# Work between an attention layer and an expert layer reordered; most low-part subtractions on GpSimd

## The chip, the cores and the metric

The kernel runs on one core of a Trainium2 chip. The metric is the device time of one execution in microseconds; the median of three runs is given. One further execution was profiled, and all rows below come from it.

## What is computed

Two transformer layers act on 2048 tokens of width 128. This case is about the end of the first layer's cross-attention and its mixture of experts:

```python
x = x + xattn0(layernorm(x), ctx)       # 8 heads of 128, context of 2048 rows of 96
t = layernorm(x)
scores = softmax(t @ gate_w.T)          # 16 experts in 4 groups
# the 2 groups with the highest maximum stay; of their experts the best 4 give the weights c
h1, h3 = t @ w1[e], t @ w3[e]           # every expert e, width 64
y = sum_e c[e] * ((silu(h1) * h3) @ w2[e])
z = (silu(t @ ws1) * (t @ ws3)) @ ws2   # shared expert, width 128
x = x + y + z
x = x + xattn1(layernorm(x), ctx)       # 16 heads of 8, 64 context rows for each of 32 batches
x = x + ternary_ffn(layernorm(x))
```

All is done in full. A product is formed from operands split in a rounded high part and a low part (value minus high part): three matmuls, high x high, high x low, low x high.

## The kernel before

The tokens stand in four chunks of 512. Each engine has its own hand-written instruction order, and semaphores are the only link between them, so the order of each list is what this case is about.

**Attention.** A block is one head and one chunk: 8 heads x 4 chunks = 32 blocks, 0 to 31; the last head's are 28 to 31. A block passes over 8 pairs of key tiles (`s`). For each, TensorE makes the scores of two pairs ahead and the values of this one, ScalarE takes two exponentials (a rounded and a full one), and the low part is their difference, `p_low`: GpSimd makes it for pairs 0 and 1, DVE for the others. TensorE waits for it before the values. When a block is done, `o_copy` and eight matmuls (L1507, the head's output) follow, and DVE adds the result to `x` (`add_head`). In blocks 29 to 31 DVE also takes the statistics of the chunk before (`ln_stats`: four row statistics, four aggregates, the variance L845), GpSimd raises the variance to -1/2 (`inverse_root`), DVE centres the rows (`ln_scale`, L859), TensorE turns them (`ln_turn`), ScalarE and DVE split them (`ln_high`, `ln_low`).

**Routing.** `gates` makes the logits in PSUM bank 7 (two small matmuls for each of 16 token tiles); DVE goes through `route_logits`, `route_groups`, `route_top` and `route_coefs`, with an exponential between the first two; TensorE turns the coefficients (`coefs_turn`) and ScalarE copies them out (`coefs_out`). It is done in three parts: part 0 is chunks 0 and 1, part 1 is chunk 2, part 2 is chunk 3. For parts 0 and 1 the exponential is ScalarE's (`route_exp`); for part 2 it is a power of e on GpSimd (L513), since ScalarE then has the function of the gate loaded.

**Expert layer.** 36 units: 4 chunks x 9 feature tiles of 128 (FT = 9), eight of two experts each, the ninth the shared expert. In its step `u` TensorE does `hidden(u)` (six matmuls), `coefs(u)` (one, which spreads the coefficients; none for the ninth tile), and y(u - 2), the three matmuls of `moe_y`. ScalarE does the gate `silu(u)`, then the rounded copy of unit u - 1 (`moe_high`). DVE multiplies (`moe_act`, two products with an operand in PSUM), and the difference of the product and its rounded copy is low(u): on GpSimd for u = 1, 4, 7, ... 34 (12 of them, L518), on DVE for the others (L1088). y(u) waits for low(u).

**Work placed between units.** `V_AT` says after which y TensorE makes a value step (`values_rows`, 16 small matmuls for four batches of the second attention); ScalarE copies each out in two halves (`v_copy`) into `V1`, which GpSimd has zeroed, and the next step waits for the copy. After a chunk's ninth unit the sum is copied out, turned back (`turn_back`) and added to `x` by DVE (`add_back`, L1094, with `ln_stats` right behind), and the rows are centred two units later.

Of the kernel before, what the change touches and what calls it, by code (L numbers as in the profile page):

```python
# [6 lines left out]
P = 128  # L7
# [7 lines left out]
def two_layer_xattn_ffn(nc: bass.Bass, t, out):  # L15
# [15 lines left out]
    M = N // B  # L31
# [23 lines left out]
    with stack:  # L55
# [25 lines left out]
        eps_ln = sb("eps_ln", [P, 1])  # L81
        scratch = sb("scratch", [P, 1])
# [78 lines left out]
        euler = sba("euler", [P, TC, E])  # L161
# [61 lines left out]
        kT_done, kT_copied, k0_masked, k_masked, v_zero, v_done, v_copied = sems("kv1", "k k_copied k0_masked k_masked v_zeroed v v_copied")  # L223
# [53 lines left out]
        LN2_LAST, GATES_LAST, COEF_LAST = 4, 6, 19  # L277
        V_AT = (7, 8, 9, 10, 15, 16, 17, 18)

        def low_by_pool(u):  # L280

            return u % 3 == 1 and u < U - 1
# [94 lines left out]
        def _(pool):  # L377
# [97 lines left out]
            def pool_body(h, weights=None, first=False, last=False):  # L475
                for qb in range(NC):
# [6 lines left out]
                    if last and qb == 0:  # L483
                        for c in range(4):
                            pool.memset(pick[:, :, E + c:E + c + 1], -1.0 - c)
                        pool.memset(euler[:], math.e)
# [19 lines left out]
            for u in range(U):  # L506
                if u == 2:
                    inverse_root(2, NC - 1)
                    pool.wait_ge(p_free, CREDIT + NI * PAIRS)
                    pool.memset(V1[:], 0.0).then_inc(v_zero, 1)  # L510
                if u == GATES_LAST + 1:
                    pool.wait_ge(sh_done, 3)
                    pool.tensor_tensor(prob[:, 0:TC, :], euler[:], logit[:, 0:TC, :], ALU.pow).then_inc(ex_done, 1)  # L513
                if u >= LN3_AT + 1 and (u - LN3_AT - 1) % FT == 0:
                    inverse_root(3, (u - LN3_AT - 1) // FT)
# [38 lines left out]
        def _(act):  # L554
# [92 lines left out]
            def act_body(h, last=False, first=False):  # L647
                for qb in range(NC):
                    i = h * NC + qb
                    more = not (last and qb == NC - 1)  # L650
                    for s in range(PAIRS):
                        if s < 6 or more:
                            exps(*((i, s + 2) if s < 6 else (i + 1, s - 6)))
                        if not more and s in (2, 6):
                            route_exp(s // 6)
# [13 lines left out]
            def v_copy(r):  # L669
# [3 lines left out]
                copy(v[0:M, :, 0, :], o[0:M, :, 0, :])  # L673
                copy(v[M:2 * M, :, 1, :], o[M:2 * M, :, 1, :]).then_inc(v_copied, 1)
# [19 lines left out]
            for u in range(U + 4):  # L694
                if 2 <= u < U:
                    silu(u)
                if u == 3:
                    coefs_out(2)
                if u == LN2_LAST + 1:
                    ln_high(2, NC - 1)  # L700
                if u - 1 in V_AT:
                    if u - 1 == V_AT[0]:
                        act.wait_ge(v_zero, 1)
                    v_copy(V_AT.index(u - 1))
                if u == COEF_LAST + 1:
                    coefs_out(3)
                if 1 <= u <= U:
# [120 lines left out]
        def _(dve):  # L828
# [179 lines left out]
            def dve_body(h, last=False, first=False):  # L1008
                for qb in range(NC):
                    i = h * NC + qb  # L1010
                    more = not (last and qb == NC - 1)
                    for s in range(PAIRS):
# [31 lines left out]
                        if last and qb and s == 4:  # L1044
                            ln_low(2, qb - 1)
                        if not more and s == 2:
                            route_logits(0)
                        if not more and s == 3:
                            route_groups(0)
                        if not more and s == 4:  # L1050
                            route_top(0)
# [3 lines left out]
                        if not more and s == PAIRS - 2:  # L1055
                            route_logits(1)
                            route_groups(1)
# [690 lines left out]
```

## Time and profile before

| | before |
|---|---|
| median of 3 runs | 1218.43 us (1218.27 to 1218.44) |
| profiled execution | 1217.78 us, of which the span is 1215.8 |
| TensorE busy | 1138.1 us (94%) |
| DVE busy | 878.6 us (72%) |
| ScalarE busy | 681.8 us (56%) |
| GpSimd busy | 315.4 us (26%) |
| chain that ended last | TensorE 80%, DVE 13%, ScalarE 2%, GpSimd 2% |

Attention fills the span up to about 947 us, the expert layer the stretch from there to about 1064, the second layer the rest. A row of a timeline gives the start, the length and the engine of an operation, its line, what it writes and reads, and in brackets the idle time before it and what ended that.

### The profile page before, as it was taken

The page shows a single profiled execution, that of the slowest core. Times are in us where ns is not written, and L with a number is a line of the kernel's source. Part 1 is how long each engine was busy: PE and PEld are TensorE (multiplying, and loading weights), DVE is VectorE, ACT ScalarE, POOL GpSimd, SP SyncE. Part 2 cuts the span into 40 slices and gives each one's busy share as a digit, 9 for nine tenths or more (in the row PEclk, how much of TensorE's full clock was granted, in tenths as well). Part 3 has the DMA queues.
Part 4 walks back from the last instruction along what each step waited for, and adds up shares of the span by engine and source line. Part 5 has one row for each costly group of instructions (what it writes and reads, how often), then busy time and mean ns, then how long its engine had stood idle before and what let it go on. Part 6 is the DMA issues. An engine that isn't in the chain of part 4 may idle for free.

```text
span 1215.8 us, 16010 instructions
## 1 busy us (share of the span) xinstructions
PE 1138.1 (94%) x5356; PEld 845.1 (70%) x5356; DVE 878.6 (72%) x1565; ACT 681.8 (56%) x840; POOL 315.4 (26%) x206
## 2 busy tenths in 40 slices
PE   5899999999999999999999999999999889968867
PEld 3667777777777777777777777777777667745546
DVE  5777776666777777776666777777777856878878
ACT  3455555666555565565665565565556435455655
POOL 5532221332111111111122111112112242265531
PEclk9999999999999999999999999999999989978888
DMA  6000000000000000000000000000000000000001
GB/s 168 20 20 20 3 9 2 1 1 0 0 0 0 0 0 0 0 0 0 0 0 0 0 0 0 0 0 1 1 1 1 1 1 1 1 1 1 1 1 35
DMA packets 8973, 8.75 MB, mean 7 GB/s; under 512 B 3011, under 2 KB 7686, under 8 KB 8838
## 3 DMA queue, kind: packets, MB, share of 16 engines
q1 hardware_dynamic: 4758, 6.40, 1.7%
q10 hardware_dynamic: 4176, 1.84, 0.6%
q8 instruction: 23, 0.38, 0.1%
q14 instruction: 16, 0.13, 0.0%
HBM read 7.19 MB, written 1.05 MB: 7 GB/s over the span
## 4 chain that ended last, share of the span: by engine, by line
PE 80%; DVE 13%; ACT 2%; issue 2%; POOL 2%; DMA 1%; DVEq 0%; ACTq 0%; POOLq 0%
PE ps L1237 21%; PE ps L1239 20%; PE ps L1238 20%; PE ps L1265 10%; PE ps L1507 2%; DVE max_part L898 2%; DVE p_lo L913 2%; DVE gmax L1137 1%; PE ps L1244 1%; DVE gsum L1144 1%; DVE x_centred L859 1%; POOL prob L513 1%; DVE tile_stats L840 1%; DMA ctxT<-in_ctxT_dram 1%; PE ps L1271 1%
## 5 line engine op out<-in xcount | busy, mean ns | idle before, releaser
L595 ACT ACTIVATE p_hi<-ps 128x1024 fp32r<-128x1024 f32 x256 | 262.7, 1026 | 367.9 <-PE ps L1239 367.9
L898 DVE TENSOR_REDUCE max_part<-ps 128x1 f32<-128x512 f32 x512 | 337.4, 685 | 86.1 <-PE ps L1265 85.9
L472 POOL TENSOR_TENSOR p_lo<-p_full,p_hi 128x1024 fp32r<-128x1024 f32 x64 | 152.1, 2398 | 685.5 <-ACT p_full L601 685.5
L601 ACT ACTIVATE p_full<-ps 128x1024 f32<-128x1024 f32 x256 | 260.9, 1019 | 0.0
L913 DVE TENSOR_TENSOR p_lo<-p_full,p_hi 128x1024 fp32r<-128x1024 f32 x192 | 240.5, 1253 | 3.3 <-ACT p_full L601 2.2
L1265 PE MATMUL ps<-ctxT_hi,q_hi 96*128 96x512 f32 x512 | 206.5, 413 | 9.7 <-DVE max_part L898 9.1
L1237 PE MATMUL ps<-p_hi,ctx_hi 128*97 128x512 f32 x512 | 205.2, 401 | 2.9 <-DVE p_lo L913 2.0
L1237 PE MATMUL ps<-q_hi,ctxT_hi 100*128 100x512 f32 x512 | 206.1, 403 | 0.9 <-DVE q_hi L908 0.9
L1239 PE MATMUL ps<-q_hi,ctxT_lo 100*128 100x512 f32 x512 | 202.4, 395 | 0.0
L1239 PE MATMUL ps<-p_hi,ctx_lo 128*97 128x512 f32 x512 | 202.1, 395 | 0.0
L1238 PE MATMUL ps<-q_lo,ctxT_hi 100*128 100x512 f32 x512 | 202.1, 395 | 0.0
L1238 PE MATMUL ps<-p_lo,ctx_hi 128*97 128x512 f32 x512 | 201.8, 394 | 0.0
L1265 PEld LDWEIGHTS ps<-ctxT_hi,q_hi 96*128 96x128 f32 x512 | 97.2, 190 | 55.1 <-DVE max_part L898 31.0
L919 DVE RECIPROCAL recip_den<-ps 128x4 f32<-128x4 f32 x32 | 5.9, 183 | 164.3 <-PE ps L1507 164.3
L1237 PEld LDWEIGHTS ps<-q_hi,ctxT_hi 100*128 100x128 f32 x512 | 97.0, 189 | 24.0 <-DVE q_hi L908 1.2
L1237 PEld LDWEIGHTS ps<-p_hi,ctx_hi 128*97 128x97 f32 x512 | 83.5, 163 | 41.8 <-DVE p_lo L913 9.0
L1238 PEld LDWEIGHTS ps<-q_lo,ctxT_hi 100*128 100x128 f32 x512 | 97.5, 190 | 21.2
L1239 PEld LDWEIGHTS ps<-q_hi,ctxT_lo 100*128 100x128 f32 x512 | 96.2, 188 | 22.5
L1239 PEld LDWEIGHTS ps<-p_hi,ctx_lo 128*97 128x97 f32 x512 | 83.2, 163 | 35.5
L1238 PEld LDWEIGHTS ps<-p_lo,ctx_hi 128*97 128x97 f32 x512 | 84.2, 164 | 31.1
L645 ACT ACTIVATE act_gate<-ps 128x512 f32<-128x512 f32 x36 | 21.5, 598 | 58.0 <-PE ps L1239 57.9
L1088 DVE TENSOR_TENSOR act_lo<-act_full,act_hi 128x512 fp32r<-128x512 f32 x48 | 33.5, 700 | 9.9 <-ACT act_hi L556 9.4
(245 smaller groups left out, 1284.8 us busy)
## 6 DMA issues: line engine op xcount, KB each, us to landing
weight_stage<-in_w_dram SPq DMA_DIRECT2D x3, 576.0 KB, 3.4
x_tok<-in_x_dram ACTq DMA_DIRECT2D x4, 256.0 KB, 6.4
out_dram<-x_tok SPq DMA_DIRECT2D x4, 256.0 KB, 2.3
ctx_k<-in_ctx_dram ACTq DMA_DIRECT2D x1, 768.0 KB, 15.2
ctxT<-in_ctxT_dram SPq DMA_DIRECT2D x1, 768.0 KB, 9.4
wq0T<-in_wq_dram SPq DMA_DIRECT2D x1, 512.0 KB, 4.0
wo<-in_wo_dram SPq DMA_DIRECT2D x1, 512.0 KB, 11.2
wk0T<-in_wk_dram SPq DMA_DIRECT2D x1, 384.0 KB, 5.4
```

Source lines behind the costliest of these rows:

```text
L472: pool.tensor_tensor(p_lo[:, j % 4, :], p_f[:, j % 2, :], f32(p_hi[:, j % 4, :]), ALU.subtract).then_inc(pl_pool_done, 1)
L595: nc.scalar.activation(p_hi[:, j % 4, :], src, ACT.Exp, scale=SCORE0).then_inc(ph_done, 1)
L601: nc.scalar.activation(p_f[:, j % 2, :], src, ACT.Exp, scale=SCORE0).then_inc(pf_done, 1)
L645: nc.scalar.activation(act_g[:, u % 2, :], ps[:, u % 2, :], ACT.Silu).then_inc(gate_done, 1)
L898: nc.vector.reduce_max(mx_part[:, k // NC, k % NC:k % NC + 1], ps[:, max_bank(k, first), :], axis=AX).then_inc(mx_read, 1)
L913: nc.vector.tensor_tensor(p_lo[:, j % 4, :], p_f[:, j % 2, :], f32(p_hi[:, j % 4, :]), ALU.subtract).then_inc(pl_done, 1)
L1088: nc.vector.tensor_tensor(act_lo[:, u % 4, :], act_f[:, u % 4, :], f32(act_hi[:, u % 4, :]), ALU.subtract).then_inc(lo_done, 1)
L1237: mm(o, l_hi, r_hi, start=start, stop=False)
L1238: mm(o, l_hi, r_lo, start=False, stop=False)
L1239: return mm(o, l_lo, r_hi, start=False, stop=stop)
L1265: mm(ps[:, max_bank(k, first), :], q_hi[0:C, i % 2, qt * P:(qt + 1) * P], ctxT_hi[0:C, kc * W:(kc + 1) * W], start=True, stop=True).then_i ...
L1507: last = mm(y_out[:, k, 0:D + 1], o_sb[:, k * P:(k + 1) * P], b_h, start=True, stop=True)
```

## The change

Part 0's gate matmuls move to the end of block 30, and its routing on DVE one or two passes earlier. Of part 1 only the logits stay in block 31; the rest moves into units 2, 4 and 6, and its coefficients are turned in unit 7. The value steps come after units 2, 3, 8, 9, 10, 15, 16 and 17. Part 2's exponential moves from GpSimd to ScalarE, which switches tables there and back. A value copy writes all 128 rows with a factor of one or zero for each row, so `V1` isn't zeroed. GpSimd makes 31 lows: all but those of units 8, 17, 26, 34 and 35. The statistics after an addition come one unit later, and so do the power on GpSimd and the centred rows. The diff, cut to this (the rest is declarations):

```diff
@@ names and units @@
+        half_rows = sb("half_rows", [P, 2])
-        euler = sba("euler", [P, TC, E])
-        LN2_LAST, GATES_LAST, COEF_LAST = 4, 6, 19
-        V_AT = (7, 8, 9, 10, 15, 16, 17, 18)
+        LN2_LAST, COEF_MORE, GATES_LAST, COEF_LAST = 4, 7, 6, 19
+        V_AT = (2, 3, 8, 9, 10, 15, 16, 17)
         def low_by_pool(u):
-            return u % 3 == 1 and u < U - 1
+            return u % FT != FT - 1 and u < U - 2
@@ GpSimd, block 28 @@
-                        pool.memset(euler[:], math.e)
+                        pool.memset(half_rows[:, 0:1], 0.0)
+                        link(pool.memset(half_rows[:, 1:2], 1.0))
+                        link(pool.memset(half_rows[0:M, 0:1], 1.0))
+                        link(pool.memset(half_rows[0:M, 1:2], 0.0))
@@ GpSimd, units @@
                     inverse_root(2, NC - 1)
-                    pool.wait_ge(p_free, CREDIT + NI * PAIRS)
-                    pool.memset(V1[:], 0.0).then_inc(v_zero, 1)
-                if u == GATES_LAST + 1:
-                    pool.wait_ge(sh_done, 3)
-                    pool.tensor_tensor(prob[:, 0:TC, :], euler[:], logit[:, 0:TC, :], ALU.pow).then_inc(ex_done, 1)
-                if u >= LN3_AT + 1 and (u - LN3_AT - 1) % FT == 0:
-                    inverse_root(3, (u - LN3_AT - 1) // FT)
+                if u >= LN3_AT + 2 and (u - LN3_AT - 2) % FT == 0:
+                    inverse_root(3, (u - LN3_AT - 2) // FT)
@@ ScalarE @@
-                        if not more and s in (2, 6):
+                        if not more and s in (0, 6):
                             route_exp(s // 6)
...
-                copy(v[0:M, :, 0, :], o[0:M, :, 0, :])
-                copy(v[M:2 * M, :, 1, :], o[M:2 * M, :, 1, :]).then_inc(v_copied, 1)
+                for h in range(2):
+                    last = nc.scalar.activation(v[:, :, h, :], o[:, :, h, :], ACT.Copy, scale=half_rows[:, h:h + 1])
+                last.then_inc(v_copied, 1)
...
-                if u == 3:
+                if u == COEF_MORE + 1:
                     coefs_out(2)
-                    if u - 1 == V_AT[0]:
-                        act.wait_ge(v_zero, 1)
+                if u == GATES_LAST + 2:
+                    route_exp(2)
+                    load_function(ACT.Silu)
                 if 1 <= u <= U:
                     moe_high(u - 1)
@@ DVE, block 31 @@
+                        if not more and s == 0:
+                            route_logits(0)
+                        if not more and s == 1:
+                            route_groups(0)
                         if not more and s == 2:
-                            route_logits(0)
+                            route_top(0)
                         if not more and s == 3:
-                            route_groups(0)
-                        if not more and s == 4:
-                            route_top(0)
                             route_coefs(0)
...
                             route_logits(1)
-                            route_groups(1)
-                            route_top(1)
-                            route_coefs(1)
@@ DVE, units @@
+                if u == 2:
+                    route_groups(1)
+                if u == 4:
+                    route_top(1)
+                if u == 6:
+                    route_coefs(1)
...
-                if u == GATES_LAST + 3:
+                if u == GATES_LAST + 4:
                     route_groups(2)
-                if u == GATES_LAST + 4:
+                if u == GATES_LAST + 6:
                     route_top(2)
-                if u == GATES_LAST + 5:
+                if u == GATES_LAST + 7:
                     route_coefs(2)
                 if 0 <= n < NC - 1 and step == 0:
-                    add_back(0, n, 6 + n % 2)
-                if 0 <= n < NC - 1 and step == 2:
+                    add_back(0, n, 6 + n % 2, stats=False)
+                if 0 <= n < NC - 1 and step == 1:
+                    ln_stats(3, n)
+                if 0 <= n < NC - 1 and step == 3:
                     ln_scale(3, n)
@@ TensorE, moe_y and attention @@
-                    pe.wait_ge(v_copied, 4)
+                    pe.wait_ge(v_copied, 5)
...
-                        if not more and s < 2:
-                            gates(4 * s, 4 * s + 4, 0, s == 1)
...
+                        if s == PAIRS - 1 and last_head and qb == NC - 2:
+                            gates(0, 2 * TC, 0, True)
@@ TensorE, units @@
-                if u == 2:
-                    pe.wait_ge(mx_read, NI * MXI)
-                    coefs_turn(2)
                 if u == LN2_LAST:
-                    pe.wait_ge(cT_copied, 3)
+                    pe.wait_ge(v_copied, 2)
                     ln_turn(2, NC - 1)
...
+                if u == COEF_MORE:
+                    pe.wait_ge(sh_done, 3)
+                    coefs_turn(2)
                 if u in V_AT:
                     if u == V_AT[0]:
-                        pe.wait_ge(sh_done, 3)
+                        pe.wait_ge(mx_read, NI * MXI)
                         pe.wait_ge(ld_l1, LD_L1)
-                    if u == V_AT[4]:
+                    if u == V_AT[2]:
+                        pe.wait_ge(cT_copied, 3)
+                    if u == V_AT[5]:
                         pe.wait_ge(x_ready, 1)
                     values_rows(V_AT.index(u))
```

## Rows read from the trace of the kernel before

**Rows 1.** Timeline, TensorE: start us, us, line, operation; [idle before <-releaser].

```profile
943.57 0.71 PE L1237 MATMUL ps<-p_hi,ctx_hi 128*97 128x512 f32 x1 [1.96 <-DVE p_lo L913]
...
956.43 0.50 PE L1237 MATMUL ps<-act_hi,expert_weights 128*128 128x512 f32 x1 [1.74 <-DVE act_lo L1088]
...
963.18 0.63 PE L1244 MATMUL ps<-ident,x_centred 128*128 128x128 f32 x4 [0.71 <-DVE x_centred L859]
...
973.71 1.62 PE L1389 MATMUL ps<-wv,ctxT 97*64 97x128 f32 x16 [1.95 <-DVE logit L958]
...
985.57 0.79 PE L1237 MATMUL ps<-act_hi,expert_weights 128*128 128x512 f32 x1 [4.06 <-POOL act_lo L518]
...
1036.17 0.50 PE L1237 MATMUL ps<-act_hi,expert_weights 128*128 128x512 f32 x1 [0.73 <-DVE act_lo L1088]
...
1062.59 0.50 PE L1237 MATMUL ps<-act_hi,expert_weights 128*128 128x512 f32 x1 [1.16 <-POOL act_lo L518]
```

**Rows 2.** Windows: stretch, length; busy us (instructions) by engine; PEclk; DMA share, GB/s.

```profile
943.57:947.30 3.73, 3.73 (x14) 2.80 (x15) 3.13 (x12) 0.41 (x2) 0.00 (x0) 0.56 0.00 0
...
956.43:960.00 3.57, 3.57 (x18) 2.96 (x19) 3.28 (x12) 1.45 (x4) 3.38 (x3) 1.00 0.00 0
...
985.57:991.30 5.73, 5.73 (x25) 4.25 (x26) 1.45 (x8) 0.57 (x2) 0.00 (x0) 0.51 0.00 0
```

**Rows 3.** Timeline, two y steps on TensorE and the low between.

```profile
1045.38 0.40 PE L1237 MATMUL ps<-act_hi,expert_weights 128*128 128x512 f32 x1
...
1047.72 0.40 PE L1237 MATMUL ps<-act_hi,expert_weights 128*128 128x512 f32 x1
...
1045.84 1.30 POOL L518 TENSOR_TENSOR act_lo<-act_full,act_hi 128x512 fp32r<-128x512 f32 x1 [5.48 <-ACT act_hi L556]
```

**Rows 4.** Timeline of TensorE in block 31; last, a window of DVE alone.

```profile
923.13 0.18 PE L1398 MATMUL ps<-gate,xT_hi 128*128 128x32 f32 x1
...
923.94 0.46 PE L1237 MATMUL ps<-p_hi,ctx_hi 128*97 128x512 f32 x1
...
939.25 0.39 PE L1237 MATMUL ps<-p_hi,ctx_hi 128*97 128x512 f32 x1
...
925.93:942.20 16.27, 13.41 (x54) 1.00 0.00 1
```

**Rows 5.** Timelines of DVE and TensorE; second, a window of DVE alone.

```profile
930.10 1.11 DVE L859 TENSOR_SCALAR x_centred<-x_tok,mean_var,row_scale 128x128 f32<-128x128 f32 x4
...
945.59:947.95 2.36, 2.05 (x10) 0.74 0.00 0
...
952.02 1.06 PE L1507 MATMUL ps<-B_h,o_sb 97*128 97x129 f32 x8
...
954.37 0.68 DVE L1081 TENSOR_TENSOR act_product<-act_gate,ps 128x512 f32<-128x512 f32 x1
...
955.69 0.69 DVE L1088 TENSOR_TENSOR act_lo<-act_full,act_hi 128x512 fp32r<-128x512 f32 x1
...
957.74 0.67 DVE L1081 TENSOR_TENSOR act_product<-act_gate,ps 128x512 f32<-128x512 f32 x1
...
1006.71 1.09 PE L1389 MATMUL ps<-wv,ctxT 97*64 97x128 f32 x16
```

**Rows 6.** One line's instructions: count, ns min/median/max, first to last start.

```profile
L845 DVE TENSOR_SCALAR row_var<-mean_var x16: 170/170/1380, 6.9 to 1176.8; 128x4 f32<-128x4 f32 x16
...
L968 DVE TENSOR_TENSOR prob<-prob,tok_inv x3: 224/291/806, 934.3 to 984.8; 128x64 f32<-128x64 f32 x2, 128x128 f32<-128x128 f32 x1
```

**Rows 7.** Timeline, ScalarE, its switch to the gate's function.

```profile
948.25 1.28 ACT L560 ACT_TABLE_LOAD   x1
...
949.65 0.58 ACT L645 ACTIVATE act_gate<-ps 128x512 f32<-128x512 f32 x1
```

**Rows 8.** GpSimd's lows and power, columns as in rows 6.

```profile
L518 POOL TENSOR_TENSOR act_lo<-act_full,act_hi x12: 1262/1292/1302, 956.5 to 1061.3; 128x512 fp32r<-128x512 f32 x12
...
L513 POOL TENSOR_TENSOR prob<-euler,logit x1: 10548/10548/10548, 973.7 to 973.7; 128x64 f32<-128x64 f32 x1
```

More of the change, by code:

```diff
@@ L1 @@
-import math
 from contextlib import ExitStack
@@ L222, in two_layer_xattn_ffn @@
             "att", "q_projected q_hi q_lo A_current o_copied y recip_den")
-        kT_done, kT_copied, k0_masked, k_masked, v_zero, v_done, v_copied = sems("kv1", "k k_copied k0_masked k_masked v_zeroed v v_copied")
+        kT_done, kT_copied, k0_masked, k_masked, v_done, v_copied = sems("kv1", "k k_copied k0_masked k_masked v v_copied")
         lg_done, sh_done, ex_done, coef_done, cT_done, cT_copied, route_zero = sems(
@@ L1089, in low, with add_back @@
                                         ALU.subtract).then_inc(lo_done, 1)
-            def add_back(k, n, b):
+            def add_back(k, n, b, stats=True):
                 dve.wait_ge(yT_turned, NC * k + n + 1)
@@ L1095, in add_back @@
                 dve.wait_ge(x_ready, NC * k + n + 1)
-                ln_stats(3 + k, n)
+                if stats:
+                    ln_stats(3 + k, n)
             for u in range(U + 1):
```

## The prediction, made before the change was run

> **What bounds the kernel now.** I read the page first. TensorE is busy nearly throughout, the chain of waits runs mostly through its matmuls, and only its idle stretches and its slow ones can be won by a new order. The timeline of TensorE from the last attention block (block 31) to the end of the expert layer then shows where it waits [rows 1]. The reader is to see who ends each wait: DVE's subtraction for the seventh key pair (1.96 us); low(0), behind the last head's sums on DVE (1.74); the centred rows of chunk 3 (0.71); the logits of chunk 3 (1.95); GpSimd's low(7), behind its power (4.06); low(23) and low(32), behind an addition and its row statistics on DVE (0.73 each, one shown); low(34) on GpSimd (1.16). Third, the windows after them [rows 2]: after the 1.96 the granted clock is 0.56 for 3.73 us, so half speed costs 3.73 x 0.44 = 1.6 more; after the 4.06 it is 0.51 for 5.73, another 2.8; after the 1.74 it stays at 1.00. I charge 1.6 behind each wait near 2 us and nothing below 1.74.
>
> The undisturbed unit comes last. Two y steps lie 2.34 us apart, which is ten matmuls of 0.233. GpSimd's low there ends at 1047.14 and its y step starts at 1047.72, so a unit whose low part GpSimd makes has 0.58 us to spare [rows 3].
>
> **The change part by part.** The sum is a list of these waits, before and after. It is taken from the profiled execution (1217.78 us, a span of 1215.8 and 2.0 around it), which lies 0.65 under the median 1218.43; the difference is taken off the median.
>
> **A. Routing of chunks 0 and 1 begins earlier.** The 16 gate matmuls move from block 31 to the end of block 30: eight took 923.94 - 923.13 = 0.81 [rows 4], so the head's output there, and DVE's sums behind it, come 1.62 later, while TensorE's total is the same. DVE then does, between its third and its seventh subtraction, what it did before, but with the routing ahead of the sixth: that stretch has 13.41 us of work [rows 4], some 14.0 with the pauses of chained operations (2.36 for 2.05 busy in [rows 5]). It starts at 925.93 + 1.62, less the 1.2 for which the variance was held behind GpSimd (1.38 against 0.17, [rows 6]): 926.3. It is the sixth that now stands last behind the routing; only the chunk's low part (a low's size, 0.69 in [rows 5]) comes after it. So the sixth ends at 926.3 + 14.0 - 0.7 = 939.6, or 939.9 if GpSimd's power holds one more operation. TensorE wants it at 939.25 [rows 4]. The wait is 0.4 to 0.7; I take 0.7, and no fall of the clock. Before: 1.96 + 1.6. Gain 2.9.
>
> **B. low(0) on GpSimd.** TensorE reaches y(0) 0.8 + 7 x 0.233 = 2.4 us after the head's output begins. In that time the gated product's second half (0.7), its rounded copy (0.6, by the gate of the same size, [rows 7]) and GpSimd's 1.29 [rows 8] have to pass: 2.7 with semaphores. The wait shrinks from 1.74 to 0.35. Gain 1.4.
>
> **C. Chunk 3's rows.** DVE now has the group ranking of chunk 2 (2.36 us, [rows 5]) ahead of the rows that TensorE turns in unit 4. From the start of the head's output: 2.35 to the end of the sums (954.37 - 952.02), product of unit 1 1.32 (955.69 - 954.37), statistics 1.4 (957.74 - 955.69 less a low of 0.69), product 2 1.3, ranking 2.36, product 3 1.3, rows 1.0: 11.1 [rows 5]. Two things can be added: the variance, held behind low(1) as in the 1.38 of [rows 6], 0.8, and one tensor operation of the ranking held behind low(2), as the 0.81 against 0.22 there, up to 1.1. So 11.1 to 13.0. TensorE's part is 0.8, then 1.63 + 0.35 + 0.7 in unit 2, 2.34 each in units 3 and 4, and two value steps at 1.02 + 0.1 (sixteen matmuls and the step to them, [rows 5]) with 0.1 of wait for the first copy: 10.5. The wait becomes 0.6 to 2.6, against 0.71. I take 2.6, because the products' pace sets low(1) and low(2) going just before those two operations; then the clock falls too: 4.2. Loss 3.5.
>
> **D. Chunk 3's logits.** TensorE still waits for them in unit 7, now ahead of coefficient turning and not of the value step. DVE no longer has low(6) (0.69) in front, so 1.95 becomes 1.3, below the 1.74 that left the clock alone. Before 1.95 + 1.6. Gain 2.2.
>
> **E. The exponential on ScalarE.** GpSimd's power of 10.5 us [rows 8] goes. In its place ScalarE switches tables twice in unit 8, ahead of the rounded copy of unit 7. A switch is 1.40 here, load to next function (949.65 - 948.25, [rows 7]); with some 0.2 for the function itself and the copy of coefficients (0.6) ScalarE is 3.6 late. Against that stand the 0.58 of [rows 3] and the value step between (1.1), less 0.23 as unit 8 has no coefficients: 2.1 of wait, with a clock fall 3.7, against 4.06 + 2.8 = 6.9. Gain 3.2.
>
> By the Trainium skill (ScalarE: Activation LUTs, What ACT_TABLE_LOAD costs) a switch is a load and a drain, 2.66 us, and E alone would be some 2.5 longer. The trace disagrees: the copy before the load ends where the load begins, and 1.40 covers all.
>
> **F. Value copies.** They now cover 128 rows with a scale from memory. No row shows that form; it is bounded by 0.58, the gate's time for twice the columns, and I take 0.46. TensorE's work hides all but the last before unit 9 (y(9) shares its bank). Loss 0.3. The zeroing of V1 that goes, and the four small fills that come in block 28, lie in stretches where GpSimd waits for ScalarE, so I cost both at nothing; uncovered, a fill would delay the next low by its own length.
>
> **G. Later chunks.** Statistics now follow one unit after the addition. DVE, rid of most lows, has 2.34 - 1.3 = 1.0 free in each unit, so an addition of a low's size fits and 1.4 of statistics leaves 0.4 over, within the 0.58. The wait of 0.73 before y(23) goes: gain 0.7. At the end the same 0.73 and GpSimd's 1.16 go, but low(34) and low(35) are DVE's, the second behind four centred rows of chunk 2 (1.0). From unit 35's start, low(34) ends at 1.7 + 0.6 + 0.6 = 2.9 for a y(34) due at 2.1, and low(35) at 2.9 + 1.0 + 0.6 = 4.5 for a y(35) due at 3.6: waits of 0.8 and 0.9. Gain 0.2.
>
> The 19 added lows cost nothing while 1.29 holds; without that cover the slower rival below applies. Sum: 2.9 + 1.4 - 3.5 + 2.2 + 3.2 - 0.3 + 0.7 + 0.2 = 6.8. Forecast 1218.4 - 6.8 = 1211.6.
>
> **The rivals.** *DVE is not held.* Then C waits 0.6 at full clock: 3.6 better, and 1208.0; with no fall of the clock at E, 1206.4. For it: the reductions and the products with a PSUM operand run beside GpSimd at their usual time. Against: the two rows of [rows 6]. By the Trainium skill (SBUF — State Buffer, Who interferes with whom) GpSimd and a DVE operation with two SBUF inputs take turns by whole instructions; by that rule C's 4.2 stands, and the trace agrees.
>
> *Switches are longer in this place.* If each held ScalarE for two loads (2.57), E's wait would be 2.1 + 2.3 = 4.4, with 2.8 of slow clock 7.2: the sum is 6.8 - 3.5 = 3.3, and 1215.1. That would be the skill's drain.
>
> *The waits move and don't shrink.* One more hold in C (1.3, low(3) against the centred rows) with the longer slow stretch (2.8) costs 2.5 more, a fall of the clock at D 1.6, a longer one at E 1.2: 1.5 of gain is left, 1216.9. For it: DVE is the fuller engine in units 1 to 7.
>
> *Slower: GpSimd becomes the bound.* In some 27 units without other waits, low has 1.29 + 0.58 = 1.87 us. If DVE holds GpSimd as GpSimd held it in [rows 6] (1.2), a low takes 2.5 and each unit waits 0.63: 17 us, and 1228.6. It outweighs the sum from 1.87 + 6.8 / 27 = 2.1 on. Against: twelve lows between DVE's products took 1.26 to 1.30 [rows 8].
>
> **How the numbers follow.** Chances: forecast (1209 to 1214.5) 0.50, not held 0.20, long switches 0.06, moved 0.16, GpSimd the bound 0.08. The range goes from the not-held case's far end, 1206.4, to just under the moved one, 1216.5; above lie GpSimd's case and part of the moved one. About 0.2%, 2.4 us, is what a measurement can tell: the first three are faster, 0.76; moved is the same, 0.16; slower 0.08.
>
> **What would show it.** A: no wait before the seventh pair, under 1 us before the sixth. B: under 0.5 before y(0). C: the longest new wait, before unit 4's turn, with ranking operations of 0.8 to 1.3 us beside GpSimd. D: about 1.3. E: two table loads in unit 8 and some 2 us before y(7). G: none before y(23). The forecast is wrong if C is well under 1 us or over 4, if the clock falls at D, or if lows leave 1.3.

## The result, and the profile after

The changed kernel takes 1208.11 us (median of 4 executions, 1205.90 to 1208.85) against 1218.35 before in the same comparison: a ratio of 0.9914 with a 95% interval of 0.9901 to 0.9926. The forecast was 1211.6 with a range of 1206.4 to 1216.5. The profiled execution took 1208.53 with a span of 1206.8, where before had 1217.78 and 1215.8: 9.0 us of span to find, for a forecast of 6.8. The page of the changed kernel, its line of busy times and its chain line:

```profile
PE 1131.4 (94%) x5356; PEld 842.3 (70%) x5356; DVE 869.5 (72%) x1546; ACT 684.4 (57%) x844; POOL 325.7 (27%) x226
...
PE 81%; DVE 13%; ACT 2%; issue 2%; DMA 1%; POOL 0%; DVEq 0%; ACTq 0%
```

GpSimd is busy for 27% of the span and TensorE still for 94%; the chain still runs mostly through TensorE. The 9 us lie in TensorE's waits. Its timeline after the change, from the outputs of block 30 (922.18) and of the last head (948.80) to the projection of the keys (1055.95), with the start of y(0) and with the waits of 0.5 us or more up to y(35):

```profile
922.18 1.14 PE L1513 MATMUL ps<-B_h,o_sb 97*128 97x129 f32 x8
...
939.63 0.45 PE L1243 MATMUL ps<-p_hi,ctx_hi 128*97 128x512 f32 x1 [0.56 <-DVE p_lo L912]
...
948.80 1.06 PE L1513 MATMUL ps<-B_h,o_sb 97*128 97x129 f32 x8
...
951.62 0.50 PE L1243 MATMUL ps<-act_hi,expert_weights 128*128 128x512 f32 x1
...
961.75 0.63 PE L1250 MATMUL ps<-ident,x_centred 128*128 128x128 f32 x4 [2.08 <-DVE x_centred L858]
...
973.12 0.66 PE L1413 MATMUL ps<-ident,spare 128*128 128x128 f32 x4 [1.34 <-DVE logit L957]
...
980.59 0.50 PE L1243 MATMUL ps<-act_hi,expert_weights 128*128 128x512 f32 x1 [1.89 <-POOL act_lo L515]
...
988.52 0.47 PE L1243 MATMUL ps<-act_hi,expert_weights 128*128 128x512 f32 x1 [0.58 <-ACT V L671]
...
1031.56 0.50 PE L1243 MATMUL ps<-act_hi,expert_weights 128*128 128x512 f32 x1 [0.62 <-POOL act_lo L515]
...
1052.17 0.50 PE L1243 MATMUL ps<-act_hi,expert_weights 128*128 128x512 f32 x1 [0.74 <-DVE act_lo L1085]
...
1053.80 0.50 PE L1243 MATMUL ps<-act_hi,expert_weights 128*128 128x512 f32 x1 [0.66 <-DVE act_lo L1085]
...
1055.95 3.60 PE L1556 MATMUL ps<-ctxT,wk 97*128 97x512 f32 x8
```

Compare [rows 1]. Columns are those of [rows 1] and, below, of [rows 2] for one engine. The wait before the seventh pair is gone and 0.56 stands before the sixth; y(0) starts 2.82 us after the head's output, where it was 956.43 - 952.02 = 4.41 [rows 1, 5]; the rows of chunk 3 now wait 2.08 (0.71 before), the logits 1.34 (1.95), y(7) 1.89 (4.06). A wait that the forecast did not have, 0.62, is that before y(25). The windows behind four of these waits, with TensorE's busy time and the granted clock:

```profile
939.63:942.60 2.97, 2.97 (x17) 1.00 0.00 0
961.75:966.00 4.25, 4.25 (x14) 0.60 0.00 0
973.12:980.00 6.88, 5.58 (x36) 1.00 0.00 0
980.59:986.00 5.41, 5.41 (x45) 1.00 0.01 3
```

Only behind the rows is it slow: 0.60 for 4.25 us costs 4.25 x 0.40 = 1.7. Behind y(7), where [rows 2] had 0.51 after 4.06 us of wait, it stays at 1.00.

Why the rows wait is in the timelines of DVE and GpSimd:

```profile
953.79 0.82 DVE L844 TENSOR_SCALAR row_var<-mean_var 128x4 f32<-128x4 f32 x1
...
956.81 1.21 DVE L972 TENSOR_TENSOR beats<-group_score 128x64 f32<-128x64 f32 x1
```

```profile
953.30 1.28 POOL L515 TENSOR_TENSOR act_lo<-act_full,act_hi 128x512 fp32r<-128x512 f32 x1 [1.73 <-ACT act_hi L553]
...
956.66 1.28 POOL L515 TENSOR_TENSOR act_lo<-act_full,act_hi 128x512 fp32r<-128x512 f32 x1 [0.96 <-ACT act_hi L553]
```

The variance takes 0.82 in place of 0.17 [rows 6] and one operation of the ranking 1.21 in place of some 0.22. Both end (954.6 and 958.0) where GpSimd's low(1) and low(2) end. Last, ScalarE in unit 8, the exponential that replaces GpSimd's power, and the 31 low parts of GpSimd in the view of their line:

```profile
975.61 1.28 ACT L632 ACT_TABLE_LOAD   x1
976.90 0.26 ACT L632 ACTIVATE prob<-logit 128x64 f32<-128x64 f32 x1
977.18 1.28 ACT L557 ACT_TABLE_LOAD   x1
...
978.58 0.61 ACT L553 ACTIVATE act_hi<-act_full 128x512 fp32r<-128x512 f32 x1
```

```profile
L515 POOL TENSOR_TENSOR act_lo<-act_full,act_hi x31: 1267/1290/1427, 950.3 to 1049.0; 128x512 fp32r<-128x512 f32 x31
```

From the first table load to the copy that y(7) waits for pass 978.58 - 975.61 = 2.97 us. The 31 low parts leave the median of [rows 8] where it was.

**Where the 9 us went.** Each step's waits and slow clock, before less after. The windows of [rows 2] give A's 1.6 and E's 2.8 before; D's slow clock and two small waits are in these rows of before, a window and two of TensorE's timeline:

```profile
973.71:980.00 6.29, 6.29 (x43) 0.73 0.00 0
```

```profile
995.96 0.47 PE L1237 MATMUL ps<-act_hi,expert_weights 128*128 128x512 f32 x1 [0.49 <-ACT V L556]
...
1058.38 0.50 PE L1237 MATMUL ps<-act_hi,expert_weights 128*128 128x512 f32 x1 [0.73 <-DVE act_lo L1088]
```

6.29 us at 0.73 cost 1.7.

| step | before | after | gain | forecast |
|---|---|---|---|---|
| A routing earlier | 1.96 + 1.6 | 0.56 | 3.0 | 2.9 |
| B y(0) | 4.41 from the output | 2.82 | 1.6 | 1.4 |
| C chunk 3's rows | 0.71 | 2.08 + 1.7 | -3.1 | -3.5 |
| D chunk 3's logits | 1.95 + 1.7 | 1.34 | 2.3 | 2.2 |
| E y(7), exponential | 4.06 + 2.8 | 1.89 | 5.0 | 3.2 |
| F y(9), value copies | 0.49 | 0.58 | -0.1 | -0.3 |
| G later chunks, end | 0.73 + 0.73 + 1.16 | 0.62 + 0.74 + 0.66 | 0.6 | 0.9 |
| sum | | | 9.3 | 6.8 |

The sum meets the span's 9.0. Of the 2.5 us between it and the forecast, 1.8 are E's.

### The profile page after: what moved, and what is told of

It reads as the page before. It is cut to its first block, busy times and chain, and to the rows that moved or that the text cites. A ratio compares the mean times of both kernels' runs of the same rounds, so it can differ in the third digit from the quotient of the medians.

```text
span 1206.8 us, 16034 instructions
## 1 busy us (share of the span) xinstructions
PE 1131.4 (94%) x5356; PEld 842.3 (70%) x5356; DVE 869.5 (72%) x1546; ACT 684.4 (57%) x844; POOL 325.7 (27%) x226
## 4 chain that ended last, share of the span: by engine, by line
PE 81%; DVE 13%; ACT 2%; issue 2%; DMA 1%; POOL 0%; DVEq 0%; ACTq 0%
PE ps L1243 21%; PE ps L1245 21%; PE ps L1244 21%; PE ps L1271 10%; PE ps L1513 2%; DVE max_part L897 2%; DVE p_lo L912 2%; DVE x_centred L858 1%; DVE gmax L1143 1%; PE ps L1250 1%; DVE tile_stats L839 1%; DMA ctxT<-in_ctxT_dram 1%; DVE gsum L1150 1%; PE ps L1277 1%; ACT x_centred L553 1%
## 5 line engine op out<-in xcount | busy, mean ns | idle before, releaser
L515 POOL TENSOR_TENSOR act_lo<-act_full,act_hi 128x512 fp32r<-128x512 f32 x31 | 40.0, 1291 | 79.7 <-ACT act_hi L553 79.7
```

The source lines that it names most:

```text
L515: pool.tensor_tensor(act_lo[:, u % 4, :], act_f[:, u % 4, :], f32(act_hi[:, u % 4, :]), ALU.subtract).then_inc(alo_pool_done, 1)
```

## The experiments

**What they are measured by.** All kernels run the same instructions ahead of the last head and behind the expert layer, and yet the rest of the span differs among those that have step A by up to 4.5 us (1210.8 - 113.9 = 1096.9 in e3, 1202.6 - 101.2 = 1101.4 in e9). Of this, 2.5 is there already at the output of block 0, which starts at 65.69 us in e3 and at 68.23 in e9. A part shows in TensorE's window from 44 to 60 us, of e3 and of e9:

```profile
44.00:60.00 16.00, 13.41 (x58) 1.00 0.11 37
```

```profile
44.00:60.00 16.00, 13.40 (x53) 0.89 0.11 37
```

The first lost nothing there, the second up to 16.0 x 0.11 = 1.8, in the same instructions. So a difference of 2 us is read from the passage, the time from the last head's output to the keys' projection (1055.95 - 948.80 = 107.15 above), in the one profiled execution of each kernel; medians decide where more is at stake. Its end before, and the output of block 30 there:

```profile
920.84 1.05 PE L1507 MATMUL ps<-B_h,o_sb 97*128 97x129 f32 x8
...
1065.46 3.60 PE L1548 MATMUL ps<-ctxT,wk 97*128 97x512 f32 x8
```

The passage took 1065.46 - 952.02 = 113.44 before [rows 5]. All runs:

| kernel | median us | ratio to before (95%) | passage us |
|---|---|---|---|
| before | 1217.0 to 1218.4 | 1 | 113.4 |
| changed | 1208.11 | 0.9914 (0.9901 to 0.9926) | 107.1 |
| e1 twelve lows | 1211.81 | 0.9952 (0.9935 to 0.9968) | 108.7 |
| e2 before, 31 lows | 1219.12 | 1.0011 (1.0000 to 1.0022) | 116.0 |
| e3 power back | 1214.05 | 0.9971 (0.9960 to 0.9983) | 113.9 |
| e4 rows first | 1208.54 | 0.9920 (0.9903 to 0.9937) | 108.6 |
| e5 before, A alone | 1217.05 | 0.9994 (0.9985 to 1.0004) | 113.3 |
| e6 longer exponential | 1208.15 | 0.9918 (0.9902 to 0.9935) | 107.6 |
| e7 power, three lows on DVE | 1204.94 | 0.9884 (0.9868 to 0.9901) | 106.3 |
| e8 all a unit later | 1208.47 | 0.9918 (0.9902 to 0.9935) | 107.1 |
| e9 as e7, rows first | 1203.28 | 0.9884 (0.9867 to 0.9900) | 101.2 |
| e10 as e8, coefficients later | 1203.78 | 0.9897 (0.9879 to 0.9916) | 102.9 |
| e11 two fills | 1205.98 | 0.9909 (0.9892 to 0.9925) | 104.1 |
| e12 as e9, five lows on DVE | 1203.46 | 0.9880 (0.9864 to 0.9897) | 101.2 |

**The lows, taken back and done alone (e1, e2).** e1 is the changed kernel, e2 the kernel before, each with the other's line:

```diff
-            return u % FT != FT - 1 and u < U - 2
+            return u % 3 == 1 and u < U - 1
```

> The changed kernel with the old choice of lows: 12 on GpSimd, 24 on DVE; all of the new order stays. Theory (the order carries the gain): y(0) waits 1.7 again instead of 0.3; the wait before chunk 3's rows shrinks, as TensorE comes later and the ranking isn't held (0.22 instead of 1.21 for its first comparison); the wait for the logits of chunk 3 is 1.9 again, perhaps with a slow clock behind it; a small wait before y(23). Together 1 to 3 us behind the changed kernel, some 1210. Rival (DVE's relief carries the gain, 19 x 0.6 = 11 us of its work): most of the gain goes, 1214 to 1217.

> The kernel before with the new choice of lows alone: 31 on GpSimd. Theory: y(0) gains 1.4, the logits of chunk 3 some 2.2 with the clock, y(23) 0.7; but GpSimd zeroes V1 for 3.5 us ahead of low(2), so y(2) waits some 3 us and the clock falls, and the power still holds low(7) for 4 us or more. Together within 2 us of the kernel before, 1216.5 to 1220. Rival (DVE's relief carries the gain): 1209 to 1212.

The lows alone gain nothing: 1.0011, and the passage is 2.6 longer. Low(2) stands behind GpSimd's zeroing of `V1` (3.52 us from 956.95) and low(7) behind the power, and TensorE waits for both; what the lows would gain with neither in their way was not run. In e2's timeline of TensorE, the seventh pair, y(2) and y(7), and the window behind the first:

```profile
942.89 0.44 PE L1237 MATMUL ps<-p_hi,ctx_hi 128*97 128x512 f32 x1 [1.97 <-DVE p_lo L913]
...
961.79 0.69 PE L1237 MATMUL ps<-act_hi,expert_weights 128*128 128x512 f32 x1 [3.04 <-POOL act_lo L518]
...
985.97 0.80 PE L1237 MATMUL ps<-act_hi,expert_weights 128*128 128x512 f32 x1 [5.60 <-POOL act_lo L518]
```

```profile
942.89:947.00 4.11, 4.11 (x22) 1.00 0.00 0
```

Up to the expert layer e2 has the instructions of the kernel before. Its seventh pair waits 1.97 and the clock stays at 1.00, where [rows 2] have 0.56 behind 1.96. So whether the clock falls behind this wait differs from execution to execution, and from block 30's output to the last head's e2 takes 949.88 - 920.17 = 29.71, 1.5 less than the profiled execution of before (31.18).

In e1 the new order without the lows loses 1.5 in the passage, within the theory's 1 to 3, and 3.7 by the medians, more than that, and stays under the rival's 1214. Its profiled execution took 1208.78 and the other three 1211.29 to 1212.56, so the passage need not show all that they lost. The waits are others, not only more: in e1 the rows hardly wait, since neither the variance nor the ranking is held (0.22 each), and DVE's own low parts make the logits late, with a slow clock of 0.65 for 4.09 us behind them:

```profile
970.41 0.66 PE L1413 MATMUL ps<-ident,spare 128*128 128x128 f32 x4 [2.33 <-DVE logit L957]
```

**The exponential taken back (e3).** GpSimd's power returns in front of low(7), and ScalarE's exponential goes:

```diff
+                if u == GATES_LAST + 1:
+                    pool.wait_ge(sh_done, 3)
+                    pool.tensor_tensor(prob[:, 0:TC, :], euler[:], logit[:, 0:TC, :], ALU.pow).then_inc(ex_done, 1)
...
-                if u == GATES_LAST + 2:
-                    route_exp(2)
-                    load_function(ACT.Silu)
```

> The changed kernel with the exponential of chunk 3 as a power on GpSimd again, ahead of low(7); ScalarE switches no tables. Theory: the power runs 10.5 us from the logits, low(7) comes at its end, y(7) waits some 6 us instead of 1.9 and the clock is at half speed for some 6 us behind it: 6 to 8 us behind the changed kernel, 1214 to 1216.5. Rival (the two switches cost as much as the power): within 2 us of the changed kernel, 1207 to 1210.

```profile
983.27 0.79 PE L1246 MATMUL ps<-act_hi,expert_weights 128*128 128x512 f32 x1 [6.25 <-POOL act_lo L521]
```

y(7) waits 6.25, and the passage is 6.8 longer: the theory's size. E is the largest step, and in the new order it is worth more wait than in the old one (4.06): between the logits and y(7) TensorE now has one value step (unit 8) where it had two (units 7 and 8), and no slow stretch (1.7) that fills time.

**Step A alone (e5).** The kernel before with the gates at the end of block 30, the exponential and DVE's routing of chunks 0 and 1 moved with them:

```diff
-                        if not more and s < 2:
-                            gates(4 * s, 4 * s + 4, 0, s == 1)
+                        if s == PAIRS - 1 and last_head and qb == NC - 2:
+                            gates(0, 2 * TC, 0, True)
```

> The kernel before with step A's move alone: the sixteen gates at the end of block 30, the exponential and DVE's routing of chunks 0 and 1 one to two pairs earlier; chunk 2's ranking, top and coefficients stay in front of the last head's sums on DVE. If A's gain is a term of its own, the 1.96 us and its slow clock go, 0.6 stays before the sixth pair, and the time is 2.9 under before: 1215. The rival, which I hold for likelier: DVE is full up to the sums, its work up to there is the same and starts no earlier, and it had only 0.83 us of idle time there; so TensorE reaches y(0) 2.9 us earlier and DVE's sums come 0.9 earlier: y(0) waits some 3.7 in place of 1.74, with a slow clock after it, and the time is that of before: 1216.5 to 1219.

```profile
922.95 1.14 PE L1508 MATMUL ps<-B_h,o_sb 97*128 97x129 f32 x8
...
949.62 1.06 PE L1508 MATMUL ps<-B_h,o_sb 97*128 97x129 f32 x8
...
954.03 0.50 PE L1238 MATMUL ps<-act_hi,expert_weights 128*128 128x512 f32 x1 [1.74 <-DVE act_lo L1089]
```

From block 30's output to the last head's pass 949.62 - 922.95 = 26.67. Before it was 952.02 - 920.84 = 31.18, and 1.62 of that are the gates, which e5 has ahead of it: a gain of 2.9, as forecast. The expectation that I held for likelier fell: y(0) waits 1.74 as in [rows 1], because the head's sums follow its output and not DVE's queue. The medians show only 1.0 less (1217.05 against 1218.06), and the ratio's interval reaches 1.0004; the profiled execution, 1215.58, was the shortest of the ten. Against e2's 29.71, in which the clock did not fall behind the seventh pair, A gains 1.4 and not 2.9. How many executions of before have that fall no trace tells; if some lack it, the medians would show less than 2.9, but this is not shown. So A's 2.9 is shown in one pair of traces and not in the time of A alone.

**What holds DVE (e11).** In the changed kernel GpSimd writes zeros in place of low(1) and low(2), which are left out:

```diff
+                if u in (1, 2):
+                    pool.wait_ge(ahi_done, u + 1)
+                    pool.memset(f32(act_lo[:, u % 4, :]), 0.0).then_inc(alo_pool_done, 1)
```

> The changed kernel with GpSimd writing zeros into the low parts of units 1 and 2 in place of making them, so these two subtractions are left out; GpSimd then reads no SBUF beside DVE's variance and ranking. If DVE's two stretched operations (0.82 against 0.17, 1.21 against 0.22, 1.6 us together) were held by GpSimd's subtractions, they take 0.17 and 0.22 here, the wait before the turn of the rows falls from 2.08 to about 0.5 and the clock stays at 1.00: 3.3 under the changed kernel in the passage (107.1 becomes 103.8). If any GpSimd operation at that place holds DVE, or the stretch has another cause, the wait stays at 2.1.

The timelines of TensorE, DVE and GpSimd:

```profile
960.61 0.63 PE L1253 MATMUL ps<-ident,x_centred 128*128 128x128 f32 x4 [0.50 <-DVE x_centred L861]
```

```profile
954.24 0.17 DVE L847 TENSOR_SCALAR row_var<-mean_var 128x4 f32<-128x4 f32 x1
...
957.04 0.23 DVE L977 TENSOR_TENSOR ties<-ties,earlier 128x64 f32<-128x64 f32 x1
```

```profile
956.89 0.53 POOL L515 MEMSET act_lo<- 128x512 f32 x1 [1.39 <-ACT act_hi L556]
```

The variance takes 0.17, DVE's operations beside the fill of 0.53 take their 0.22 and 0.23, the wait is 0.50, the clock stays at 1.00 (5.39 us from 960.61), and the passage is 3.0 shorter. So 1.6 of step C's 2.08 is GpSimd's subtractions holding DVE, the other 0.5 stays without them, and the rival in which DVE is not held (C waits 0.6 at full clock) is what the chip does once they are gone.

**The clock behind y(7) (e6, e4).** e6 makes ScalarE longer behind the exponential:

```diff
                     route_exp(2)
                     load_function(ACT.Silu)
+                    for j in range(2):
+                        nc.scalar.activation(pad[:, j, :], ident[:], ACT.Silu)
```

> The changed kernel with two more activations of 128 columns on ScalarE behind the exponential in unit 8, some 0.6 us together. The wait of 1.89 us before y(7) becomes 2.5 in every theory. If the length of a wait decides whether the granted clock falls, it falls here, to about 0.6 for some 6 us, as it did behind the same step of the kernel with the ranking behind the rows: 0.6 + 2.6 = 3.2 over the changed kernel, 1211.5. If it does not decide, the clock stays at 1.00 and only the 0.6 is lost: 1208.9.

TensorE's wait and the window behind it:

```profile
980.61 0.50 PE L1246 MATMUL ps<-act_hi,expert_weights 128*128 128x512 f32 x1 [2.30 <-POOL act_lo L516]
```

```profile
980.61:986.00 5.39, 5.39 (x45) 1.00 0.01 3
```

The wait grows to 2.30, for 2.5 expected, and the clock stays at 1.00; 0.4 is lost in the passage, and the median is that of the changed kernel to 0.04: the second theory. e4 was made for step C: the ranking behind the rows, so that the rows don't wait for it.

```diff
-                if u == 2:
-                    route_groups(1)
...
                 if u == 3:
                     ln_scale(2, NC - 1)
+                    route_groups(1)
```

> The changed kernel with the ranking of chunk 2 moved behind the centred rows of chunk 3 on DVE (from unit 2 to the end of unit 3). Theory: the 2.1 us before chunk 3's turn in unit 4 go, and with them the slow clock behind (1.7); the ranking then stands before product 4 and makes y(4) wait 0.7 to 1.7. Net 2 to 3 us better than the changed kernel, 1205 to 1206. Rival (DVE is full in units 1 to 7, so the wait only moves): within 0.8 us of the changed kernel.

By TensorE's timeline and the window behind y(7), the rows no longer wait, 0.46 and 0.82 appear in unit 6, before the second hidden product and before y(4), and 0.23 more at the logits (1.57), and y(7) waits exactly as in the changed kernel; behind it the clock is another:

```profile
965.63 0.50 PE L1242 MATMUL ps<-act_hi,expert_weights 128*128 128x512 f32 x1 [0.82 <-POOL act_lo L515]
...
978.96 0.50 PE L1242 MATMUL ps<-act_hi,expert_weights 128*128 128x512 f32 x1 [1.89 <-POOL act_lo L515]
```

```profile
978.96:986.00 7.04, 7.04 (x29) 0.56 0.01 2
```

Up to the logits TensorE is 1.7 us ahead of the changed kernel (971.48 - 948.82 = 22.66 from the head's output, against 24.32). So the waits did not only move, as the rival had it: the theory's gain is there in part. Then 7.04 us at 0.56 cost 3.1, and the passage is 1.4 longer, the median the same: the rival's time, by a fall of the clock that neither theory had. With 1.89 the clock falls here and not in the changed kernel; with 2.30 in e6 it does not. The length of the wait alone does not decide, and by e2's seventh pair the instructions ahead of it do not either. What does stays open.

**Towards a better version (e7 to e10, e12).** e7 gives the power back to GpSimd, keeps low(7), low(9) and low(10) off its queue and gives the logits a unit more:

```diff
-            return u % FT != FT - 1 and u < U - 2
+            return u % FT != FT - 1 and u < U - 2 and u not in (7, 9, 10)
...
-        LN2_LAST, COEF_MORE, GATES_LAST, COEF_LAST = 4, 7, 6, 19
-        V_AT = (2, 3, 8, 9, 10, 15, 16, 17)
+        LN2_LAST, COEF_MORE, GATES_LAST, COEF_LAST = 4, 8, 6, 19
+        V_AT = (2, 3, 9, 10, 15, 16, 17, 18)
```

> The changed kernel with the exponential of chunk 3 as a power on GpSimd again, but with the low parts 7, 9 and 10 on DVE, so that none is queued behind the power, and the coefficient turning of chunk 2 one unit later, its value steps in units 2, 3, 9, 10, 15 to 18. My theory: the power holds nothing of DVE, so the 1.89 before y(7) goes, and so does the 1.34 for the logits: 3.2 under the changed kernel, 1205. The rival: DVE is full in units 1 to 13, the three low parts (0.69 each) and the shorter cover only move the waits on, to y(8) or y(11), or to the ranking: 1207.5 or more.

```profile
996.38 1.09 PE L1398 MATMUL ps<-wv,ctxT 97*64 97x128 f32 x16 [1.54 <-DVE x_tok L1094]
```

```profile
996.38:1001.00 4.62, 4.62 (x25) 0.63 0.00 0
```

The waits for the logits and before y(7) are gone, 3.2. A new one of 1.54 stands before the value step in unit 15, which needs the first addition; DVE comes to that late, behind chunk 3's coefficients. The clock falls behind it: 4.62 x 0.37 = 1.7. So 0.9 is left in the passage; both theories had a part of it. The median, 1204.94, is the theory's 1205; but the profiled execution took 1207.32 and the other three 1202.00 to 1205.07, so whether those had the new wait and its fall is not shown. e8 puts chunk 3's rows, gates and turning a unit later too:

```diff
+        LN2_LAST, COEF_MORE, GATES_LAST, COEF_LAST = 5, 9, 7, 19
+        V_AT = (2, 3, 4, 10, 15, 16, 17, 18)
```

> As the kernel with the power and three low parts (here 9, 10, 11) moved, and in addition everything of chunk 3's routing a unit later: its rows turned in unit 5, its gates in unit 7, the coefficient turning in unit 9, value steps in units 2, 3, 4, 10, 15 to 18. A unit of TensorE is 2.34 us and the step of values that comes ahead of the turn 1.1; DVE's products in a unit are 1.3. So the rows' wait of 2.08 with its slow clock (1.7) goes, 3.8 under the former kernel if the logits then don't wait, 1201.5; if DVE is full throughout, part of it comes back at the logits (some 1 to 2): 1203. The rival, in which all of it comes back there with a slow clock: 1205 or more.

No wait before the rows, but 1.62 before the gates, and the wait before the value step grows to 2.52: the rival. In e9 and e10 the coefficients of chunk 3 come after the first addition, in unit 16, and e9 (built on e7) has the ranking behind the rows as e4:

```diff
-                if u == GATES_LAST + 7:
+                if u == GATES_LAST + 10:
                     route_coefs(2)
```

> The kernel with the power on GpSimd and the low parts 7, 9 and 10 on DVE, with two moves on DVE in addition: the ranking of chunk 2 behind the centred rows of chunk 3, in unit 3, and the coefficients of chunk 3 behind the first addition, in unit 16. Theory: the second takes away the 1.54 us before the value step in unit 15 and its slow clock (1.7), the first the 2.10 before the turn of the rows and its slow clock (1.7), for some 1.3 of new waits before y(3) and y(4); so the passage from the last head's output to the keys' projection, 106.3 there, becomes 100.5 and the time some 5.5 shorter, 1199.5. The rival: the clock falls behind the new waits, or the logits wait again: 104 in the passage, 1203.

> The kernel with everything of chunk 3's routing a unit later, with the coefficients of chunk 3 behind the first addition, in unit 16, in addition. Theory: the 2.52 us before the value step in unit 15 and the slow clock behind it (1.7) go, and nothing else moves: the passage, 107.1 there, becomes 103, the time 1204. The rival: the coefficients are then late for their turning in unit 19, where a wait of some 2 comes: 105 to 107, 1206 to 1208.

In the passage both came out near their theory: 101.2 and 102.9 (100.5 and 103 expected). In the time e10 did too (1203.78 for 1204), but e9's 1203.28 is the rival's 1203 and not the theory's 1199.5. e9's waits between the head's output and y(9):

```profile
964.42 0.50 PE L1245 MATMUL ps<-xT_hi,expert_weights 128*128 128x512 f32 x1 [0.47 <-DVE act_full L1084]
...
966.44 0.50 PE L1245 MATMUL ps<-act_hi,expert_weights 128*128 128x512 f32 x1 [0.81 <-POOL act_lo L521]
...
982.53 0.47 PE L1245 MATMUL ps<-act_hi,expert_weights 128*128 128x512 f32 x1 [0.58 <-ACT V L677]
```

```profile
962.00:1050.00 88.00, 83.88 (x432) 1.00 0.00 1
```

The clock is 1.00 through 88 us. e9 is 5.9 us shorter in the passage than the changed kernel, and by the ratios (0.9884 and 0.9914) 3.7. Its ratio is also that of e7, so what it gains on e7, 5.0, is shown in the passages of the two profiled executions and not in the times. e12 is e9 with low(1) and low(2) on DVE too:

> The kernel with the power on GpSimd, three low parts on DVE, the ranking behind the rows and the coefficients behind the first addition, with the low parts 1 and 2 made by DVE too. There GpSimd's two subtractions held DVE's variance (0.82 against 0.17) and rows (1.65 against 1.11), 1.2 us in all, for 1.4 us of subtractions that DVE was spared. If a hold costs DVE what its own subtraction would, the two versions come out alike: the passage, 101.2 there, stays within 0.5 and so do the waits before y(3) and y(4) (0.47 and 0.81). If GpSimd's speed in making them counts (1.29 and a semaphore against 0.69), the waits shrink, down to 100.3. If DVE's fuller queue counts, the rows of chunk 3 wait again: over 102.

The passage is the same to 0.02 us, though a wait lies elsewhere (0.53 before y(1), none before unit 6's hidden product); the variance and the rows take 0.17 and 1.11 again: there a hold by GpSimd costs DVE what its own subtraction would.

## Why the prediction was right, and where it was wrong

**A, B, D, F** held to 0.2 us each. A's own stretch gave 2.9 for 2.9 in e5, though 1.5 of it is the slow clock of one execution of before, which e2 did not have; D's rule, that a low of 0.69 less leaves 1.3 of wait, gave 1.34; a value copy took 0.47 for 0.46.

**C** was right in mechanism and nearly in size: wait 2.08 for 2.6, slow clock 1.7 for 1.6. Of the two choices behind it, that the products' pace sets low(1) and low(2) going just before the variance and a tensor operation of the ranking, both happened, with 0.82 and 1.21; e11 takes the holds away and the wait falls to the lower bound's 0.6 (0.50). By the Trainium skill (SBUF — State Buffer, Who interferes with whom) a DVE operation with two SBUF inputs contends with a GpSimd instruction that reads SBUF and not with one that only writes it; e11's fill, with 0.23 beside it, agrees. The variance reads one SBUF operand (`mean_var`) and was held as well: 0.82 in place of 0.17.

**E is the step that failed.** "2.1 of wait, with a clock fall 3.7": the wait was 1.89, the fall did not come, and the step gained 5.0 for 3.2. What failed is a rule set up ahead of the sum, "I charge 1.6 behind each wait near 2 us and nothing below 1.74". Two falls behind 1.96 and 1.95 and one stay behind 1.74 were too few rows to make the wait's length the cause: a fall came behind 1.54 in e7 and none behind 2.30 in e6, nor behind 1.97 in e2, with the instructions of before. At C it fell in each of the four traces with that wait (2.08 to 2.10 in the changed kernel, e3, e6 and e7); why there and not at E stays open. The 1.6 belonged into the range as a term with both ends; it would have widened C by as much downwards. The switches of tables were costed well: two loads of 1.28, the exponential, 0.26, and one more activation make 2.97. By the Trainium skill (ScalarE: Activation LUTs, What ACT_TABLE_LOAD costs) one switch is 2.66, load and drain, and two would be an estimated 5.3; these rows show no drain.

**G** missed a wait. That before y(23) went as forecast, and the last two were 0.74 and 0.66 for 0.8 and 0.9. But 0.62 came before y(25). In the changed kernel's timeline chunk 1's variance, now one unit after its addition, is held at 1027.18 for 1.00, beside low(24) at 1026.86, and the product of unit 25 starts only at 1028.09. It is the hold of step C, which I had not looked for in later units.

**The rivals.** GpSimd the bound: no, 31 lows at 1.29. Longer switches: no. The waits move and don't shrink: not in the change as a whole, but that is what e8 did and, in its profiled execution, e7 for the most part. DVE is not held: false for this kernel, shown by e11. Yet the 1208.11 lies on this rival's 1208.0 and just under the forecast's own 1209 to 1214.5: the time came there in the main by the fall that E did not have, while C's price was paid, so that its nearness to 1208.0 is chance.

## What to carry to other kernels

Count what a moved operation starts beside: a subtraction taken off a full engine is no gain where the engine that now makes it holds it for as long (e9 against e12). Moving one late step uncovers the next one on the same engine, so move it and its follower together: in the profiled passages e7 and e8 gained 0.9 and nothing, and 5.0 and 4.2 came with one line more (e9, with the ranking moved as well, and e10), though the times of e7 and e9 do not differ. Where a term hangs on whether the clock falls behind a wait, keep it in the range with both ends.

## What was not expected of the hardware

The granted clock stayed at 1.00 behind waits of 1.74, 1.89 and 2.30 us and fell to 0.56 to 0.63 behind 1.54, 1.89 and 2.08, in kernels that differ by a few operations. Behind the same seventh pair, with the same instructions ahead of it, it fell to 0.56 behind 1.96 in the kernel before and stayed at 1.00 behind 1.97 in e2. And GpSimd does not hold DVE by every operation that reads two SBUF operands. In e7, GpSimd's power and a low part of DVE beside it:

```profile
973.35 10.55 POOL L516 TENSOR_TENSOR prob<-euler,logit 128x64 f32<-128x64 f32 x1 [0.45 <-DVE logit L960]
```

```profile
977.32 0.68 DVE L1088 TENSOR_TENSOR act_lo<-act_full,act_hi 128x512 fp32r<-128x512 f32 x1
```

The power ran 10.55 us, and the three DVE subtractions of two SBUF inputs that fell into it took 0.68 each, their usual time. By the rule on two SBUF inputs cited for C they would have waited for it; here the measurement decides.
